# Layer 2 of a factorised interaction network with one more group of products split on VectorE

### What does this kernel compute?

```python
e = jnp.stack([tbl_f[ids[:, f]] for f in range(39)], axis=1)        # 2048 x 39 x 16, float32
x0 = xk = e
for idx, (W, b) in enumerate(params):                                # W: 39 x fk x 128
    z = jnp.einsum('bhd,bkd,hks->bsd', x0, xk, W) + b[None, :, None]
    z = jax.nn.relu(z)
    if idx != n_layers - 1:
        xk = z[:, :64, :]
        direct.append(z[:, 64:, :])
    else:
        direct.append(z)
z = jnp.sum(jnp.concatenate(direct, axis=1), axis=-1)                # 2048 x 256
h = jnp.concatenate([z, dense_ctx], axis=1)
h = jnp.maximum(h @ W_top1 + b_top1, 0.0)
h = jnp.maximum(h @ W_top2 + b_top2, 0.0)
y = h @ W_top3
```

### What does the change do?

Layer 2 has the kinds V G N G V G N G V G instead of N G V G N G V G N G: V and N change places, so that there are three V groups and two N groups, where there were two and three. The 8 product slots are counted over the groups that use one (all but V). The number of split groups in a block is now 64, no multiple of 6, so the slots of high and low parts begin anew with each block, and the first splits of a block wait for the last use of their slot in the block before.

```diff
@@ -52,7 +52,7 @@
 AHEAD = (FIELDS + 1) // 2
 
 WHOLE, ON_VECTOR, ON_POOL = "N", "V", "G"
-KINDS = {0: "GVNN", 1: "NGVGNGVGNN", 2: "NGVGNGVGNG"}
+KINDS = {0: "GVNN", 1: "NGVGNGVGNN", 2: "VGNGVGNGVG"}
 BEFORE_START = 10
 LO_PASSES = 5
 LO_LATER = 2
@@ -78,26 +78,26 @@
 class Group:
 
 
-    def __init__(self, layer, g, number, split, part):
+    def __init__(self, layer, g, number, split, part, held):
         chunks = PAIR_CHUNKS if layer == 0 else CHUNKS
         self.layer, self.g, self.c = layer, g, g * GROUP
         self.n = min(GROUP, chunks - self.c)
         self.kind = KINDS[layer][g]
-        self.number, self.split, self.part = number, split, part
+        self.number, self.split, self.part, self.held = number, split, part, held
         self.same_rows = rows(layer, self.c) == rows(layer, self.c + self.n - 1)
 
 
 def stretch(layers):
 
-    out, number, split, part = [], 0, 0, {ON_VECTOR: 0, ON_POOL: 0, WHOLE: 0}
+    out, number, split, part, held = [], 0, 0, {ON_VECTOR: 0, ON_POOL: 0, WHOLE: 0}, 0
     for layer in layers:
         out.append([])
         for g, kind in enumerate(KINDS[layer]):
-            out[-1].append(Group(layer, g, number, split, part[kind]))
-            number, split = number + 1, split + (kind != WHOLE)
+            out[-1].append(Group(layer, g, number, split, part[kind], held))
+            number, split, held = number + 1, split + (kind != WHOLE), held + (kind != ON_VECTOR)
             part[kind] += 1
     for group in (g for layer in out for g in layer):
-        group.all = [g for layer in out for g in layer]
+        group.holders = [g for layer in out for g in layer if g.kind != ON_VECTOR]
         group.splits = [g for layer in out for g in layer if g.kind != WHOLE]
     return out, number, split, part
 
@@ -107,7 +107,8 @@
 START, START_GROUPS, START_SPLITS, START_PARTS = stretch([0])
 BLOCK, BLOCK_GROUPS, BLOCK_SPLITS, BLOCK_PARTS = stretch([1, 0, 2] * TILES)
 assert WHOLE not in (KINDS[1][TWIN // GROUP], KINDS[2][TWIN // GROUP])
-assert BLOCK_GROUPS % SLOTS == 0 and BLOCK_SPLITS % PARTS == 0
+START_HELD, BLOCK_HELD = len(START[0][0].holders), len(BLOCK[0][0].holders)
+assert BLOCK_HELD % SLOTS == 0 and BLOCK_SPLITS >= 2 * PARTS
 LAST, _, _, _ = stretch([1, 0, 2] * (TILES - 1) + [1, 2])
 
 
@@ -129,29 +130,25 @@
 
 
 def slot(i, group):
-    return (group.number if i is None else START_GROUPS + group.number) % SLOTS
+    return (group.held if i is None else START_HELD + group.held) % SLOTS
 
 
 def part_slot(i, group):
-    return (group.split if i is None else START_SPLITS + group.split) % PARTS
+
+    return PARTS - START_SPLITS + group.split if i is None else group.split % PARTS
 
 
 def slot_before(i, group):
 
 
-    at = group.number
-    while True:
-        at -= SLOTS
-        if at >= 0:
-            where, before = i, group.all[at]
-        elif i is None or is_first(i) and -at > START_GROUPS:
-            return None, None
-        elif is_first(i):
-            where, before = None, START[0][at]
-        else:
-            where, before = i - 1, BLOCK[0][0].all[at]
-        if before.kind != ON_VECTOR:
-            return where, before
+    at = group.held - SLOTS
+    if at >= 0:
+        return i, group.holders[at]
+    if i is None or is_first(i) and -at > START_HELD:
+        return None, None
+    if is_first(i):
+        return None, START[0][0].holders[at]
+    return i - 1, BLOCK[0][0].holders[at]
 
 
 def splits_before(i, group):
@@ -162,9 +159,10 @@
     if i is None:
         return None
     if is_first(i):
-        start = START[0][0].splits
-        return number(None, start[at]) if -at <= len(start) else None
-    return number(i - 1, BLOCK[0][0].splits[at])
+        at += START_SPLITS
+        return number(None, START[0][0].splits[at]) if at >= 0 else None
+    used = group.split + (BLOCK_SPLITS - 1 - group.split) // PARTS * PARTS
+    return number(i - 1, BLOCK[0][0].splits[used])
 
 
 LAYER_GROUPS = {0: START[0], 1: BLOCK[0], 2: BLOCK[2]}
@@ -723,11 +721,11 @@
 
             def multiply(i, group):
 
-                at, before = slot_before(i, group)
                 if group.kind == ON_VECTOR:
                     if i is not None or group.part > 0:
                         dve.wait_ge(lo_ready[ON_VECTOR], part_number(i, group))
-                elif before is not None:
+                elif slot_before(i, group)[1] is not None:
+                    at, before = slot_before(i, group)
                     if before.kind == WHOLE:
                         dve.wait_ge(product_used, number(at, before) + 1)
                     else:
```

### What did one profiled run look like?

One profiled execution on the slowest core, in us unless ns is written; L12 is line 12 of the kernel. 1 busy time (PEld: TensorE's weight loads), 2 busy tenths in 40 slices (PEclk: granted clock), 3 DMA queues, 4 the chain that ended last, 5 costly groups with the idle time before them and its releaser, 6 DMA issues.

```text
span 2500.2 us, 31925 instructions
## 1 busy us (share of the span) xinstructions
PE 2412.0 (96%) x8832; PEld 1593.4 (64%) x8832; DVE 2282.4 (91%) x2074; ACT 1321.8 (53%) x1568; POOL 2137.7 (85%) x1303
## 2 busy tenths in 40 slices
PE   0799999999999999999999999999999999999998
PEld 0466666666666666666666666666666666666665
DVE  1699899898989989899898989989899898989986
ACT  1355555555555555555555555555555555555543
POOL 6899899898989989899898989989899898987654
PEclk9999999999999999999999999999999999999999
DMA  3745655554645636655555645635555555645631
GB/s 96 250 154 217 221 184 184 207 202 182 235 152 204 231 136 220 220 180 188 205 203 183 235 152 204 231 134 221 217 184 187 208 199 184 235 149 205 229 127 73
DMA packets 119943, 476.77 MB, mean 191 GB/s; under 512 B 22997, under 2 KB 55398, under 8 KB 79659
## 3 DMA queue, kind: packets, MB, share of 16 engines
q1 hardware_dynamic: 90784, 466.64, 50.3%
q0 software_dynamic: 19968, 5.15, 2.0%
q10 hardware_dynamic: 9163, 4.64, 0.7%
HBM read 468.55 MB, written 7.74 MB: 190 GB/s over the span
## 4 chain that ended last, share of the span: by engine, by line
PE 93%; POOL 4%; issue 1%; DVE 1%; DMA 1%; ACT 0%; POOLq 0%; DVEq 0%
PE z_bank L892 36%; PE z_bank L905 17%; PE z_bank L868 17%; PE z_bank L907 16%; POOL gathered_x L436 3%; PE xk L860 2%; PE side L924 2%; PE side L932 1%; POOL product_lo L444 1%; PE side L850 1%; PE xk L857 1%; DVE products L741 1%; DMA x_bcast<-x0t_scratch 0%; PE side L939 0%; DMA ids_all<-in_ids 0%
## 5 line engine op out<-in xcount | busy, mean ns | idle before, releaser
L444 POOL TENSOR_TENSOR product_lo<-products,product_hi 128x1024 fp32r<-128x1024 f32 (+1 forms) x640 | 1523.5, 2396 | 197.1 <-ACT product_hi L581 184.0
L741 DVE TENSOR_TENSOR products<-xk,x_bcast 128x1024 f32<-128x1024 f32 x1024 | 1210.2, 1216 | 15.5 <-PE xk L860 7.6
L581 ACT CAST product_hi<-products 128x1024 fp32r<-128x1024 f32 (+1 forms) x640 | 672.1, 1050 | 762.0 <-DVE products L741 742.2
L892 PE MATMUL z_bank<-products,w_whole 128*128 128x512 f32 (+1 forms) x2176 | 1026.7, 594 | 3.0 <-DVE products L741 3.0
L905 PE MATMUL z_bank<-product_hi,w_hi 128*128 128x512 f32 (+1 forms) x1920 | 826.9, 442 | 18.1 <-ACT product_hi L581 18.1
L436 POOL DMA_INDIRECT gathered_x<-in_tbl,ids_now x624 | 608.2, 975 | 143.6 <-issue 127.8
L868 PE MATMUL z_bank<-product_lo,w_hi 128*128 128x512 f32 (+1 forms) x1920 | 726.1, 459 | 0.3
L907 PE MATMUL z_bank<-product_hi,w_lo 128*128 128x512 f32 (+1 forms) x1792 | 702.9, 392 | 0.0
L892 PEld LDWEIGHTS z_bank<-products,w_whole 128*128 128x128 f32 (+1 forms) x2176 | 407.4, 189 | 309.9 <-issue 263.8
L868 PEld LDWEIGHTS z_bank<-product_lo,w_hi 128*128 128x128 f32 (+1 forms) x1920 | 360.7, 189 | 208.8 <-issue 152.6
L905 PEld LDWEIGHTS z_bank<-product_hi,w_hi 128*128 128x128 f32 (+1 forms) x1920 | 361.7, 188 | 147.2 <-issue 65.3
(11 more groups left out here) (41 smaller groups left out, 698.3 us busy)
## 6 DMA issues: line engine op xcount, KB each, us to landing
x_bcast<-x0t_scratch SPq DMA_DIRECT2D x256, 1024.0 KB, 5.7
x_pair<-x0t_scratch SPq DMA_DIRECT2D x64, 1638.0 KB
x_bcast<-x0t_scratch SPq DMA_DIRECT2D x64, 768.0 KB, 4.8
x_bcast<-x0t_scratch SPq DMA_DIRECT2D x64, 256.0 KB, 4.7
x_stack<-x0t_scratch SPq DMA_DIRECT2D x64, 234.0 KB
gathered_x<-in_tbl,ids_now POOLq DMA_INDIRECT x624, 3.5
x0t_scratch<-x0t SPq DMA_DIRECT2D x16, 256.0 KB
x0t_scratch<-x0t SPq DMA_DIRECT2D x16, 160.0 KB
```

Source lines behind the costliest of these rows:

```text
L444: nc.gpsimd.tensor_tensor(product_lo[0:r, at, 0:group.n, :], product_of(i, group, group.c, group.n), product_hi[0:r, at, 0:group.n, :].bit ...
L581: nc.scalar.copy(product_hi[0:r, at, 0:group.n, :], product_of(i, group, group.c, group.n))\
L741: last = nc.vector.tensor_tensor(product_of(i, group, c, n), a.unsqueeze(1).broadcast_to([r, n, COLS]), b, ALU.mult)
L892: last = nc.tensor.matmul(z_now, w_whole[0:r, place[which, c], :], product_of(i, group, c, 1)[:, 0, :], start=(c == 0), stop=(ends and lat ...
```

### How long did it take before?

| | |
|---|---|
| time, median of 3 runs | 2508.75 us (2505.78 to 2508.99) |
| profiled execution | 2502.06 us, its span 2500.2 us |
| TensorE busy | 2412.0 us, 96%; granted clock 0.998 |
| VectorE busy | 2282.4 us, 91% |
| GpSimd busy | 2137.7 us, 85% |
| ScalarE busy | 1321.8 us, 53% |
| chain that ended last | TensorE 93%, GpSimd 4%, VectorE 1%, DMA 1% |
| mean of a product on VectorE, 128x1024 (L741) | 1216 ns |
| mean of a low part on VectorE (L748), on GpSimd (L444) | 1216 ns, 2396 ns |
| mean of an addition of 128x512 on VectorE (L783, L788) | 693 ns, 1896 ns |

### Faster or slower?

Run time went up by 2.1%.

The kernel after takes 2560.97 us (2559.8 to 2561.15), against 2507.27 us for the kernel before in the same comparison: ratio 1.0214, 95% interval 1.0197 to 1.0232, some 54 us slower. The forecast was 2504 us, with a range of 2491 to 2522.

A forecast was written before the change was run, and what follows sets the result against it. TensorE was taken to bound the stretch where the change acts. Its 22 us saving, less 16 x 1.1 us given back in the two tight tiles, made -4.4 us: about 2504 us, range 2491 to 2522.

The forecast's parts named there:

- TensorE's shorter work: Layer 2, a group split instead of whole: TensorE works 0.34 us less per tile, 22 us over 64 tiles.
- VectorE's additional work: One more low part on VectorE per tile: 1.13 us per tile, 4.5 us per block, fitting on average into its waits.
- The last low part stays where it was: End of layer 2, third and fourth tile: TensorE, 0.34 us earlier, must wait; 1.1 us per block given back.
- The addition hides the work: VectorE's addition L788, 1.90 us where L783 takes 0.69, would mostly hide the extra 1.13 us per tile.
- Slots: Block start: the shorter cycle of product_hi costs nothing, the fourth split before being used by then; product slots bound nobody.
- The other side: Addition hides nothing, VectorE falls behind in three tiles, TensorE waits: 1.2 us per block lost, 2528 us; slower 0.26.

### Why was the prediction wrong?

**The cause of the 54 us.** A place is the number of a group in layer 2, from 0; a conversion is ScalarE's rounding of a product to its high part; the evacuations are ScalarE's copies of the layers' results, 1.9 us in a row or more. In layer 2, ScalarE's conversion of place 5 starts 1.7 to 2.0 us later than before. It is late for two reasons that add up: VectorE now does the low part of place 0 ahead of the product of place 3, so that this product, its conversion and the evacuations queued behind it on ScalarE come 1.1 us later; and the new V group at place 4 puts a conversion of 1.0 us between these evacuations and place 5. GpSimd's low part of place 5 waits for this conversion, and GpSimd has no slack to make up for it: before, a gather already stood right ahead of its last low part, which started 0.2 us after its high part was there. Now its last low part of the layer starts 1.0 to 1.9 us later, at 16.8 to 17.6 us from the layer's first product instead of 15.8. TensorE waits for it at the end of layer 2 in nearly every tile, and for the high part of place 4 as well: its layer 2 takes 15.75, 16.37 and 16.16 us in tiles 2 to 4, where it took 14.8 and its own work is 14.4. With the evacuations done one group earlier, and nothing else different from the kernel after, the loss fell from 2.14% to 0.28%, so 47 of the 54 us came back; with the low part of place 0 one product later it fell to 0.91%; with V at place 8 only, so that neither half exists, it was 0.31%.

**The third tile is late for another reason.** The earlier evacuations shortened TensorE's layer 2 by 1.0 to 1.2 us in tiles 1, 2 and 4, and not at all in the third (16.37 and 16.36 us), where the last low part stayed at 16.9 us. There the product of place 7 and a gather set the time. The product has two low parts of VectorE ahead of it, where it had one, so its conversion ends at 13.3 us instead of 12.2, and GpSimd issues a gather between the low part of place 7 and the last one. (The change also moved the gathers, which are shared out by the table of kinds: in tiles 1, 2 and 4 none stands right ahead of the last low part any more.) That this is worth the 1.6 us which this tile lost was not shown by a run of its own: with all gathers taken out of the middle of layer 2 the last low part was back at 15.7 us, but TensorE waited elsewhere.

**TensorE's shorter work: right.** The forecast said 0.34 us less per tile. With V at place 8 only, layer 2 of the second tile, where TensorE does not wait, went from 14.79 to 14.40 us. But the gain of 22 us hardly comes through in any kernel that was run. The kernel before with one more VectorE instruction per tile took 2515 us (ratio 1.0047), the changed ones without the delay on ScalarE 2511 and 2513 (1.0028 and 1.0031): so 2 to 5 us of the 22, and even that is near the edge of the intervals.

**VectorE's additional work: size right, effect too small.** The forecast had 1.13 us per tile, mostly hidden. Alone, in the kernel before, one such instruction per tile cost 12 us (1.0030 to 1.0063).

**The last low part stays where it was: this is the step that failed.** The forecast said that VectorE has two low parts ahead of the last product before as after, so that TensorE would only meet the old margin of 0.16 us, 0.34 us earlier, and give back 1.1 us per block (a size that it took and did not work out). The count was right, and the last product does start at 13.3 us in two of four tiles (13.6 and 14.2 in the others). But the last low part also needs GpSimd, which comes from places 5 and 7, and these need ScalarE. I looked at the last product alone and never put the new conversions into ScalarE's queue, because ScalarE is only 53% busy. The evacuations stand in that queue at the very place where the new V group asks for a conversion. The forecast had a block 0.3 us shorter; it became 3.9 us longer, 4.8 us more in layer 2 and 0.9 us less in layer 0.

**The addition hides the work: wrong way.** VectorE's addition of layer 2's output was to shrink; in the page its mean grew from 1.90 to 2.24 us. It hid a part only where nothing but the instruction was added (2.02 to 1.61 us between 500 and 2300 us). In the kernel after it took 2.45 us in the same stretch, and 2.08 with the evacuations one group earlier.

**Slots: right as far as the traces show.** At a block's start the first high part is ready 2.07 us ahead of TensorE, against 2.29 before. The list of ScalarE's waits has one that would be for a slot, in one place per block and put down to TensorE (24.2 us, 11 times from 500 to 2300 us), but there the conversion starts 0.03 us after its own product ends on VectorE, so it is the product that it waited for. The new slots were not tried alone; the kernel with V at place 8 only has them too, and lost 0.31% in all.

**The other side.** The forecast's strongest way to be slower was 2528 us: VectorE falls behind by 0.8 us in three tiles, and TensorE waits 1.0 us in the third and 1.6 in the fourth. This does happen, but it is the small part of the loss. With V at place 8 only, VectorE starts layer 2 in these two tiles 0.6 and 0.8 us later against TensorE than before, TensorE's layer 2 takes 15.41 and 15.70 us there with 14.40 of its own work, and the kernel is 0.31% slower than before. The large part is ScalarE's order: leaving out 107 us of VectorE's work in the kernel after gave back only some 20 us.

**What adds up and what stays open.** The 54 us split into 47 that the earlier evacuations gave back and 7 that they left. The 7 can be read as 12 for VectorE's work, as measured alone, less 5 of TensorE's gain; this 5 is what is left over, and no run shows it by itself. These are differences between kernels, not independent terms: moving GpSimd's gathers back to their old places, on top of the earlier evacuations, cost 39 us, and taking them out of the middle of layer 2 cost 21 us without and 45 us with the earlier evacuations, as each delays another low part. Whether the gain of 22 us can be had with other places for the gathers was not found.

### What carries over to other kernels?

When one group of work changes its kind, write down its new place in the queue of every engine it passes, the half-idle ones too, and look at what stands there in a row; a share of 53% says nothing about the two microseconds behind one particular instruction. When several engines each have less than a microsecond to spare, follow the last consumer back through all its inputs, the engine that makes it included, and not only through the datum that comes last today. And see what else is computed from the table that is changed: here the places of the gathers moved with it. When a remedy works, look at it tile by tile: here it left the third tile as it was, and so showed a second cause.

### What did the runs show of the hardware?

An addition of 128x512 on VectorE with both inputs in SBUF takes 0.69 us, and much longer while GpSimd does a low part from SBUF. Timelines of the kernel after, GpSimd and VectorE:

```profile
1257.95 2.38 POOL L442 TENSOR_TENSOR product_lo<-products,product_hi 117x1024 fp32r<-117x1024 f32 x1
...
1258.22 2.67 DVE L786 TENSOR_TENSOR block_sum<-block_sum,direct 128x512 f32<-128x512 f32 x1
1260.81 0.68 DVE L781 TENSOR_TENSOR block_sum<-block_sum,direct 128x512 f32<-128x512 f32 x1
```

The addition starts 0.27 us after GpSimd began and ends at 1260.89, 0.56 us after GpSimd's end; the next one, beside a gather, takes 0.68. In this profile all 43 additions that start during a low part of GpSimd end 0.55 to 0.56 us after it, and the other 53 take 0.68 or 0.69. Products and low parts on VectorE, which read one input from PSUM, take 1.20 to 1.23 us whatever GpSimd does. The Trainium skill ("SBUF — State Buffer", Who interferes with whom) says that a VectorE instruction with two SBUF inputs and a GpSimd instruction that reads SBUF exclude each other, whichever is issued first, and that one with at most one SBUF input does not contend. The trace agrees that they exclude each other, and on the second point. On the order it does not: with the gathers taken out of the middle of layer 2, additions start shortly ahead of a low part of GpSimd and still come second.

```profile
1111.25 3.30 DVE L786 TENSOR_TENSOR block_sum<-block_sum,direct 128x512 f32<-128x512 f32 x1
...
1111.60 2.39 POOL L442 TENSOR_TENSOR product_lo<-products,product_hi 117x1024 fp32r<-117x1024 f32 x1
```

In that profile 42 additions start 0.26 to 0.48 us before the low part by their records; the low parts take their usual 2.37 to 2.41 us, and the additions end 0.56 us after them. For a kernel of this kind it means that GpSimd's delays come back on VectorE: the mean of the addition of layer 2's output was 2.02 us before, 2.45 after, 3.28 in this last kernel, and 1.61 with only a VectorE instruction added.
